# Two-layer graph attention with a binary layer: the last pair's projection in the first attention windows, the first sums of every pair on VectorE, and the low-bits branch at the end

## What was changed

- Projection: the loops run over 12 pairs. Pair 13 is made in windows 1 and 2 of the attention, in the places where the product with the values is not there yet, in its two banks; its eviction, sums and splits follow there in windows 1 to 5.
- Of the eight sums of a pair, VectorE makes the first two of the keys (T1, T3) and of the queries (S1, S3); GpSimd makes the other four. The evicted queries have two buffers in place of one, and the query sums one of their own.
- The first layer's start loads x ahead of the weights, scales and turns the first tiles of x earlier, and turns one tile more ahead (4 for 3).
- Second attention layer: the signs of the weight are made in four parts in windows 6 to 9, in place of one in window 3.
- Binary layer: the usual body runs without a branch and no longer waits for the last accumulation; the branch on the low bits stands behind it, with the other body only.

```diff
     def pool_program(pool):
         def sum_keys(i):
-            pool.tensor_tensor(b[:, T1], b[:, B12], b[:, B11], ALU.subtract)...
-            pool.tensor_tensor(b[:, T3], b[:, B22], b[:, B12], ALU.subtract)...
+            pool.wait_ge(keys_begun, done + 1)
             pool.tensor_tensor(b[:, T2], b[:, B22], b[:, T1], ALU.subtract)...
             pool.tensor_tensor(b[:, T4], b[:, B21], b[:, T2], ALU.subtract)...
-        for i in range(J):
-            if i < J - 1:
-                sum_keys(i)
-            sum_queries(i)
+        for i in range(last_pair):
+            sum_keys(i)
+            end_query_sums(pool, i)
...
+    def begin_key_sums(dve, i):
+        dve.wait_ge(rows_copied, 4 * (first_pair + i) + 3)
+        dve.tensor_tensor(b[:, T1], b[:, B12], b[:, B11], ALU.subtract).then_inc(keys_begun, 1)
+        dve.tensor_tensor(b[:, T3], b[:, B22], b[:, B12], ALU.subtract).then_inc(keys_begun, 1)
+    def begin_query_sums(dve, i):
+        dve.wait_ge(rows_copied, 4 * (first_pair + i + 1))
+        dve.tensor_tensor(query_sum(i, S1), a[:, A21], a[:, A22], ALU.add).then_inc(queries_begun, 1)
+        dve.tensor_tensor(query_sum(i, S3), a[:, A11], a[:, A21], ALU.subtract).then_inc(queries_begun, 1)
...
     def dve_program(dve):
-        for i in range(J):
+        for i in range(last_pair):
             for two in (0, 1):
-                if 2 * i + X_RING + two < T:
-                    x_lo_half(dve, 2 * i + X_RING + two)
+                if 2 * i + RING + two < T:
+                    x_lo_half(dve, 2 * i + RING + two)
                 if i >= 1:
                     (keys_lo_half, sums_lo_half)[two](dve, i - 1)
-            if i < J - 1:
-                values_lo_half(dve, i)
+            begin_key_sums(dve, i)
+            begin_query_sums(dve, i)
+            values_lo_half(dve, i)
...
     def pe_program(pe):                      # projection
-        for t in range(T):
+        for t in range(T - 2):
...
     def pe_program(pe):                      # attention
         def mix(w, u, piece):
+            if LAST_ROWS <= w + LAG < LAST_ROWS + 2:
+                now["last_rows"](pe, T - 2 + w + LAG - LAST_ROWS, u, piece)
             if not 0 <= w < windows:
                 return
...
-                    sp.wait_ge(signs_made, 1)
+            if last_layer and 0 <= w - 6 < DC:
+                make_signs(w - 6)
...
-        by_low_bits(pe, tiles_of)
+        pe.wait_ge(scores_read, layers * J * (4 * WIDE + 2))
+        for t in range(EARLY_TILES):
+            pe.wait_ge(adj16_loaded[t], 16)
+            add_products(t, range(T - 2))
...
+        if_low_bits(pe, split_tiles)
```

More of the change, by code:

```diff
@@ L395, in row_scales, with query_sum, query_sums, rows_of_sums @@
     def row_scales(t):
-        return 2 * layer + (1 if t < early else 2)
+        if layer == 0:
+            return 1 if t < 2 else 2 if t < FIRST else 3
+        return 3 + (1 if t < early else 2)
+    def query_sum(i, n):
+        return kb[:, 0, T1 + n - S1] if i == last_pair else vs[:, n - S1]
+    def query_sums(i):
+        return (kb[:, 0, T1:] if i == last_pair else vs[:]).rearrange("p b n -> p (b n)")
+    def rows_of_sums(i):
+        return last_sum_rows if i == last_pair else sum_rows
+    def rows_of_keys(i):
+        return last_key_rows if i == last_pair else key_rows
+    def turned(t):
+        return x_t_last[:, t - T + 2] if t >= T - 2 else x_t[:, t % RING]
+    def keys_made(i):
+        return kb[:, 0, 0:4] if i == last_pair else kb[:, i % 2, B11:]
+    def row_bank(t, side):
+        i, two = t // 2, t % 2
+        return p_rows[:, 3 + 4 * side if i == last_pair else 4 * (i % 2) + 2 * two + side]
     def load_x(sp, i):
@@ new lines, in copy_rows @@
+    def copy_rows(act, t, side):
+        i, two = t // 2, t % 2
+        act.wait_ge(rows_made, 2 * (first_tile + t) + side + 1)
+        bank = row_bank(t, side).rearrange("p (b n) -> p b n", n=H)
+        if side == 0:
+            if i >= 2:
+                act.wait_ge(keys_lo, first_pair + i - 1)
+            into = kb[:, i % 2, B11:B22] if two == 0 else kb[:, i % 2, B12:B22 + 1:3]
+            if i == last_pair:
+                into = kb[:, 0, 2 * two:2 * two + 2]
+        else:
+            if i >= 2:
+                act.wait_ge(queries_begun, 2 * (first_pair + i - 1))
+                act.wait_ge(queries_summed, 2 * (first_pair + i - 1))
+                act.wait_ge(values_lo, first_pair + i - 1)
+            elif i == 0 and layer > 0:
+                for u in (0, 1):
+                    act.wait_ge(stored[u], 16 * first_pair)
+            into = va[i % 2][:, 2 * two:2 * two + 2]
+        act.activation(into, bank, ACT.Copy, scale=evict[:, t:t + 1]).then_inc(rows_copied, 1)
@@ new lines, in last_rows @@
+    def last_rows(pe, t, side, part):
+        if part == 0:
+            pe.wait_ge(turn_sem(t), landed_turn(t))
+            pe.wait_ge(rows_copied, 4 * (first_pair + last_pair - 1 + side) if t == T - 2
+                       else 4 * (first_pair + last_pair) + 1 + side)
+        cols = slice(D, 2 * D) if side == 0 else slice(0, D)
+        for c in range(part * DC // 2, (part + 1) * DC // 2):
+            for n, (xh, wh) in enumerate(((HI, HI), (HI, LO), (LO, HI))):
+                last = pe.matmul(row_bank(t, side), turned(t)[:, xh * DC + c, :], w16[:, wh, c, cols],
+                                 start=(c == 0 and n == 0), stop=(c == DC - 1 and n == 2))
+        if part == 1:
+            last.then_inc(rows_made, 1)
@@ L500, in sp_program @@
     def sp_program(sp, turn_first_queries):
         if layer == 0:
+            load_x(sp, 0)
             for c in range(DC):
                 sp.dma_start(w_raw[:, c], w_stack[layer, c * P:(c + 1) * P, :]).then_inc(w_loaded[c], 16)
-            for i in range(LOADS_AHEAD):
+            for i in range(1, LOADS_AHEAD):
                 load_x(sp, i)
-            for t in range(X_RING):
+            for t in range(RING):
                 turn_x(sp, t)
@@ L526, in sp_tail, with turn_last_keys, store_last_sums @@
     def sp_tail(sp):
-        for i in range(J - 2, J):
-            turn_keys(sp, i)
-            store_sums(sp, i)
+        turn_keys(sp, J - 2)
+        store_sums(sp, J - 2)
+    def turn_last_keys(sp):
+        turn_keys(sp, last_pair)
+    def store_last_sums(sp):
+        store_sums(sp, last_pair)
     def pool_program(pool):
@@ L636, in lo_w, with see_w @@
                                      op0=ALU.mult, op1=ALU.subtract).then_inc(w_split, 1)
+        def see_w(c):
+            dve.wait_ge(w_loaded[c], 16)
+            dve.reduce_max(facts[:, 12 + c:13 + c], w_raw[:, c], AX_X,
+                           apply_absolute_value=True).then_inc(w_seen, 1)
         if layer == 0:
+            dve.wait_ge(squared, 2)
+            scale_rows(dve, slice(0, 2))
+            see_w(0)
+            x_lo_half(dve, 0)
+            see_w(1)
+            x_lo_half(dve, 1)
+            see_w(2)
+            see_w(3)
+            peak_of_pieces(dve)
+            scale_w(dve)
             for c in range(DC):
[L640 to L643, removed]
+                lo_w(c)
             square_rows(2)
             square_rows(3)
[L646 to L654, removed]
+            scale_rows(dve, slice(2, FIRST))
             x_lo_half(dve, 2)
-            for t in range(FIRST + 1, T, 2):
+            square_rows(FIRST + 1)
+            x_lo_half(dve, 3)
+            for t in range(FIRST + 3, T, 2):
                 square_rows(t)
@@ L676, in make_rows @@
                 pe.wait_ge(accumulated, earlier_units - 1 + i)
-            out = p_rows[:, 4 * (i % 2) + 2 * two + side]
+            out = row_bank(t, side)
             cols = slice(D, 2 * D) if side == 0 else slice(0, D)
@@ L944, in sp_program @@
                 ahead["load_piece"](sp, piece_windows[w])
-            if last_layer and w == 4:
-                for q in range(DC):
-                    sp.wait_ge(signs_made, 1)
-                    sp.dma_start_transpose(signs_t[:, :, q * P:(q + 1) * P],
-                                           sign_rows[:, q * D:(q + 1) * D]).then_inc(signs_turned, 16)
-            if step == 2 and i + 1 < J:
+            if w == 3:
+                now["turn_last_keys"](sp)
+                if last_layer:
+                    sp.wait_ge(rows_made, 2 * T * layers)
+                    sp.dma_start(weight_rows[:].rearrange("p (r n) -> p r n", n=D),
+                                 weight.rearrange("(r p) n -> p r n", p=P)).then_inc(weight_loaded, 16)
+            if w == 4:
+                now["store_last_sums"](sp)
+            if last_layer and 0 <= w - 7 < DC:
+                q = w - 7
+                sp.wait_ge(signs_made, max(q, 1) + 1)
+                sp.dma_start_transpose(signs_t[:, :, q * P:(q + 1) * P],
+                                       sign_rows[:, q * D:(q + 1) * D]).then_inc(signs_turned, 16)
+            if step == (5 if i == 0 else 2) and i + 1 < J:
                 for n in range(3):
@@ L967, in sp_program @@
```

(108 more changed lines are left out.)

327 lines of the change are left out of this document (142 added, 185 removed).

## The program it belongs to

```python
def _gat_layer(x, W, adj):                  # twice, W is 512 x 1024
    Wh, Ws = jnp.split(x @ W, 2, axis=-1)
    a = softmax(Wh @ Ws.T, axis=-1) * adj
    return leaky_relu(a @ Wh + x, 0.01)
# x: 3327 x 512, adj: 3327 x 3327 of zeros and ones
x = layernorm(x + gat(gat(x, W[0]), W[1]))
xw = max(sign(x), 0) @ sign(weight).T       # weight 512 x 512
x = layernorm(x + relu(adj @ xw))
```

## Baseline

| what | value |
|---|---|
| median of 3 runs | 2243.96 us |
| profiled execution, its time and its span | 2246.06 us, 2244.3 us |
| granted TensorE clock, mean | 0.988 |
| TensorE busy | 2132.0 us (95%) |
| VectorE busy | 1566.4 us (70%) |
| ScalarE busy | 905.8 us (40%) |
| GpSimd busy | 758.5 us (34%) |
| TensorE waiting for the turned x | 41.4 us in 14 waits, the longest 21.5 |
| TensorE waiting for ScalarE's copy of scores | 36.4 us in 15 waits, the longest 7.6 |

### Profiler output for the unedited kernel

One profiled execution on the slowest core, in us unless ns is written; L12 is line 12 of the kernel. 1 busy time (PEld: TensorE's weight loads), 2 busy tenths in 40 slices (PEclk: granted clock), 3 DMA queues, 4 the chain that ended last, 5 costly groups with the idle time before them and its releaser, 6 DMA issues.

```text
span 2244.3 us, 38593 instructions
## 1 busy us (share of the span) xinstructions
PE 2132.0 (95%) x13260; PEld 1297.7 (58%) x13260; DVE 1566.4 (70%) x3989; ACT 905.8 (40%) x2043; POOL 758.5 (34%) x677
## 2 busy tenths in 40 slices
PE   5987999999999999999997899999999999999899
PEld 2435666665666666664434566666666666665344
DVE  6666777787777777776765477767677766766464
ACT  5664343443444444433664334444344444433000
POOL 2884232222222223222885233323233332322000
PEclk9999999999999999999999999999999999999999
DMA  7898767777787787769898588887788888779793
GB/s 218 164 184 178 145 154 158 161 158 142 153 157 151 161 158 157 161 134 243 167 180 199 120 169 152 172 178 154 156 166 165 166 169 172 159 156 223 210 288 118
DMA packets 779095, 380.12 MB, mean 169 GB/s; under 512 B 642576, under 2 KB 700944, under 8 KB 777232
## 3 DMA queue, kind: packets, MB, share of 16 engines
q1 hardware_dynamic: 768080, 341.82, 70.0%
q0 software_dynamic: 3328, 22.16, 7.2%
q10 hardware_dynamic: 7488, 13.63, 1.8%
HBM read 206.18 MB, written 59.11 MB: 118 GB/s over the span
## 4 chain that ended last, share of the span: by engine, by line
PE 66%; POOL 11%; DVE 10%; issue 6%; DMA 2%; ACT 2%; SPq 2%; ACTq 0%; POOLq 0%; DVEq 0%
PE banks L1024 31%; PE banks L998 25%; PE banks L1499 7%; PE banks L1007 2%; POOL vb_p L553 2%; POOL vb_p L550 2%; DVE x_rows_a L1268 1%; DVE halves_a L1234 1%; DVE row_a L1189 1%; POOL kb_p L541 1%; POOL row_a L1170 1%; POOL kb_p L543 1%; PE banks L987 1%; POOL vb_p L551 1%; POOL vb_p L555 1%
## 5 line engine op out<-in xcount | busy, mean ns | idle before, releaser
L1024 PE MATMUL banks<-values,probs_t_a 128*128 128x512 f16 x4056 | 959.0, 379 | 0.4 <-DVE acc_a L1256 0.4
L1170 POOL TENSOR_TENSOR row_a<-row_a,adj_rows_a 128x512 f32<-128x512 f32 (+1 forms) x364 | 458.9, 1276 | 1189.2 <-ACT row_a L1107 1153.2
L1024 PEld LDWEIGHTS banks<-values,probs_t_a 128*128 128x128 f16 x4056 | 397.1, 98 | 378.1 <-issue 2.1
L998 PE MATMUL banks<-keys_t,q_even_a 128*128 128x256 f16 x3528 | 439.7, 276 | 37.6 <-ACT row_a L1099 32.3
L1099 ACT ACTIVATE row_a<-banks 128x256 f32<-128x256 f32 x468 | 177.0, 378 | 647.2 <-PE banks L998 627.3
L1234 DVE SCALAR_TENSOR_TENSOR halves_a<-row_a,halves_a 128x512 f16<-128x512 f32 (+1 forms) x364 | 279.7, 768 | 226.0 <-ACT halves_a L1122 223.2
L998 PEld LDWEIGHTS banks<-keys_t,q_even_a 128*128 128x128 f16 x3528 | 346.6, 99 | 143.4 <-ACT row_a L1099 25.7
L998 PE MATMUL banks<-keys_t,q_odd_a 128*128 128x256 f16 x3024 | 372.5, 273 | 11.4 <-DVE peaks_a L1189 7.2
L998 PEld LDWEIGHTS banks<-keys_t,q_odd_a 128*128 128x128 f16 x3024 | 294.6, 98 | 101.1 <-DVE peaks_a L1189 12.9
L1107 ACT ACTIVATE row_a<-row_a,shift_a,scales 128x512 f32<-128x512 f32 (+1 forms) x364 | 281.2, 774 | 156.9 <-DVE shift_a L1224 156.7
L683 PE MATMUL banks<-w_p,x_t_p 128*128 128x512 f16 x1248 | 279.3, 386 | 41.4 <-DMA x_t_p<-x_p 41.4
(11 more groups left out here) (113 smaller groups left out, 1502.1 us busy)
## 6 DMA issues: line engine op xcount, KB each, us to landing
adj_rows_a<-adj_rows SPq DMA_DIRECT2D x312, 256.0 KB, 3.3
adj_t<-adj_blocks POOLq DMA_DIRECT2D x104, 208.0 KB, 4.0
keys_t<-adj_t SPq DMA_DIRECT2D x26, 832.0 KB, 6.4
s_rows<-sum_rows_p SPq DMA_DIRECT2D x26, 512.0 KB, 2.8
x_rows_a<-x_rows SPq DMA_DIRECT2D x52, 256.0 KB, 3.6
values<-x_rows SPq DMA_DIRECT2D x13, 512.0 KB, 5.8
adj_rows_a<-adj_rows SPq DMA_DIRECT2D x52, 128.0 KB, 2.7
x_mid<-x_rows_a SPq DMA_DIRECT2D x26, 256.0 KB, 3.4
```

The costliest lines, as they stand in the source:

```text
L998: last = pe.matmul(bank(w, name), queries(pair_of(w), q_block, qh, c), keys_t[:, kh, k_block, c, cols], start=(first and c == 0 and n == 0 ...
L1024: last = pe.matmul(out_bank(u), probs_t[:, turned_slot(w), u, ph * tiles + j, :], values[:, 4 * step_of(w) + j, vh, :], start=(j == 0 and ...
L1170: pool.tensor_tensor(piece, piece, adj_rows[:, n % ADJ_RING, 0:width(w)], ALU.mult).then_inc(masked, 1)
```

## Expected

It took GpSimd to pace the projection and TensorE to bound attention and binary layer. Terms of 20, 16, 3, 3 and 5 us sum to 47: 2244 less 47 is 2197 us, range 2175 to 2222 us.

## On the chip

The kernel now needs 2.8% less time.

The kernel takes 2179.07 us after the change (median of 4 runs, 2177.67 to 2180.86), against 2243.53 us before beside it: a ratio of 0.9715, with a 95% interval of 0.9703 to 0.9727. That is 64.5 us less, 17.5 us more than the forecast 47.

What follows compares the result with a forecast made beforehand.

Steps and rivals of the forecast that it cites:

- The pace of a pair: Projection: a pair goes from 11.71 us to 10.4 to 10.9; 0.9 us for 11 pairs and two layers, about 20 us.
- Why GpSimd set the pace: Projection: with T1, T3, S1 and S3 moved to VectorE, GpSimd falls below TensorE's need of about 10.4 us a pair.
- The last pair: First attention windows: the last pair's matmuls go where TensorE stood idle; 8 us for each layer, 16 us.
- The branch: Between attention and binary layer: TensorE loses 5.52 us; at the end the branch costs perhaps 1 us, so 5 us back.
- Start and signs: Start of the first layer 3 us, signs made in parts 3 us, both estimates.
- The rival: VectorE or DMA hold pairs at 11.7 us, last pair delays windows: about 2246 us; within 0.2% 0.03, slower 0.04.

## Review

### Why the prediction was right in direction and range and 17.5 us short

The change took 64.5 us off, where 47 were forecast, and the main cause is the pace of the projection. Before, GpSimd set it, at 11.71 us for each pair of tiles; after, TensorE does, at 10.36. With GpSimd making all eight sums again and one buffer for the evicted queries, everything else as changed, the kernel took 2222.3 us in place of 2179.1: 43 us of the 64.5.

- **The pace of a pair.** The prediction expected a pair to fall to 10.4 to 10.9 us and took 0.9 us for 11 pairs and two layers, about 20 us. That GpSimd would leave the pace to TensorE was right and the size was off, by half: this is the term that was mis-sized, 20 us forecast and 43 measured. Of its own range it took the slow end, and the pair came to 10.36, 1.35 us less than before, which makes 30 us by its own sum. It had nothing for the rest: while an engine behind TensorE sets the pace, the stage does not end with TensorE's last matmul. With the old pace back, TensorE stood 10.73 us behind its first scores, and the second pair of the first attention came 20.6 us later, only 12.5 of them from the longer run of matmuls.
- **The clock.** The prediction counted waits alone. The same 13260 matmuls were busy for 15.3 us less after the change, with a granted clock of 0.995 for 0.988 in the mean; the other 49.9 of the 65.2 us between the profiled executions are idle time. No run separates these 15 us from the waits that went with them.
- **Why GpSimd set the pace.** The prediction gave it to the number of sums: four of them to VectorE, and GpSimd falls below TensorE's need. That is one of two ways, and it was enough: the forecast of this step came true. With the sums back on GpSimd and two buffers of evicted queries kept, the kernel took 2186.3 us, 7 us more than with the change; with one buffer and the sums on VectorE 2178.3 us, no more at all. Either part alone takes away at least 36 of the 43 us. Before, GpSimd was busy for only 33.75 of 40 us: of each 11.71 us it spent 1.4 waiting for ScalarE's copy of the next keys, which came behind a copy of queries that itself stood 4.37 us waiting for the single buffer that GpSimd was still reading. With two buffers and all eight sums GpSimd is busy for 39.37 of 40 us and makes them in 10.14 us a pair, which is enough, barely. The prediction did not see the second buffer as a cause. Whether the larger number of x tiles turned ahead is needed for the new pace was not tried.
- **The last pair.** The prediction counted 16 us for moving the last pair of tiles into idle time of the first windows. With the pair's matmuls and evictions put ahead of the first window, the kernel took 2193.1 us, 14 us more. With 40 of its 48 matmuls left out it took 2169.0 us, 10 us less. So the place is worth about what was forecast, but about 10 us of the pair's work still show there: some 7 of the 17 us taken out are hidden.
- **The branch.** The prediction counted 5 us for moving the branch on the low bits behind the usual body. TensorE's gap between attention and binary layer, 5.52 us on the chain of waits, is gone, and from the last matmul to the end of the span it is 5.6 us, where it was 5.5, so the branch costs nothing that shows in its new place. But the stretch behind the second pair of the second attention became only 3.6 us shorter: TensorE's waits ahead of the sign products grew from 7.7 to 11.0 us, 7.4 of them now for turned bits of the last tiles. Loads of 832 KB stand among these transposes on the same queue; that they delay them was not tried.
- **Start and signs.** The prediction counted 3 us each for the earlier start and for the signs made in parts. The first matmul started at 20.28 us, where it was 21.49, so 1.2 us. The signs were not tried by themselves. Before, the two operations that make them stood on the chain of waits with 3.0 us, and after they stand nowhere on it; the second layer's stretch gained 26.8 us and the first layer's 25.3 with its start, so some 3 us are possible and not shown.
- **What it did not count.** The finish of a pair's tiles was moved one window later in the first attention. With it put back the kernel took 2186.5 us, 7.5 us more: in window 3 VectorE also adds the pair's rows, and TensorE waited about 0.7 us in nearly every pair for the score banks. Other small edits (the score banks swapped, the loads of adj for the binary layer at other windows) were not tried by themselves.
- **The rival.** By the strongest argument against, VectorE or the DMA engines would become the new pacers, and the last pair would delay the first windows by as much as it saved. VectorE is busy 17.4 of 20 us and the DMA engines are at a share of 1.04, where it was 0.82 from 60 to 100 us before, and TensorE still waits for neither in the projection. The last pair's delay is there, but at about 10 us it did not undo the gain.

The three undone parts give 43, 14 and 7.5 us, together 64.5. That this is just the whole gain is chance: they overlap in the first windows, and the earlier start and the branch come on top.

### What to carry to other kernels

An engine that sets the pace and is yet idle for part of each period (here 1.4 of 11.71 us) may be held by a handshake and not by its work alone: look for the copy that waits for a buffer which this engine frees, and for what its program puts behind that copy, since a second buffer may give nearly all that moving work away gives (here 36 of 43 us). A pace set by an engine behind TensorE can cost twice, once in each period and once at the end of the stage, where the backlog is worked off before the next stage can run (here 12.5 and 8.1 us in the first layer). And in a large change list the small edits as well: one loop index in the steady part was worth 7.5 us.

### What the runs showed of the hardware that was not expected

The same sum of GpSimd, 128x256 f32 with two inputs, takes from 0.72 to 2.50 us, and the long ones stand beside VectorE's operations. The timelines of the kernel before, GpSimd first and VectorE below, beside each other from 138 us and nearly alone from 1188 us:

```profile
138.84 2.50 POOL L553 TENSOR_TENSOR vb_p<-vb_p 128x256 f32<-128x256 f32 x1
...
1188.80 0.72 POOL L550 TENSOR_TENSOR vb_p<-vb_p 128x256 f32<-128x256 f32 x1
...
1190.18 0.72 POOL L553 TENSOR_TENSOR vb_p<-vb_p 128x256 f32<-128x256 f32 x1
```

```profile
138.22 2.55 DVE L485 TENSOR_TENSOR key_rows_p<-kb_p,key_rows_p 128x1792 f16<-128x1792 f32 x1
...
1186.72 1.53 DVE L466 TENSOR_TENSOR values<-vb_p,values 128x1024 f16<-128x1024 f32 x1
1190.65 2.13 DVE L485 TENSOR_TENSOR key_rows_p<-kb_p,key_rows_p 128x1792 f16<-128x1792 f32 x1 [2.40 <-ACT key_rows_p L477]
```

The slow one ends at 141.34 us, 0.57 after VectorE's subtraction of 1,792 elements; the quick one of the same line begins in a gap of VectorE's, from 1188.25 to 1190.65, and is two thirds done when the gap ends. The sum of line 550 lies wholly in that gap and takes 0.72 us too, where it took 1.71 us in the pair at 136 us, a time that the prediction read as its work. So most of such a long sum looks like waiting that counts as busy, and busy time is a poor measure of GpSimd's work: a hundred operations left it (677 to 577) and took 140.8 us along, while VectorE, which got them, became 20.1 us busier. The Trainium skill, "SBUF — State Buffer", section "SBUF: two separate sides", says that a GpSimd operation that reads SBUF and a VectorE operation with two SBUF inputs contend for a shared pair of ports, and that whichever starts first holds it as an exclusive lock for its whole instruction while the other is blocked; the trace agrees, with 2.50 us beside such an operation and 0.72 without one.
